# Pointwise layers 2 and 4 as plain float32 matmuls, and the output's bias added at the FIR stage's last eviction

**Trace summary.** The page is one execution under the profiler, slowest core; times in us unless marked ns, Lnnn a source line. Parts: engine busy times, 40 slices in busy tenths (PEclk is TensorE's granted clock), DMA queues, the critical chain, the costliest instruction groups (busy, mean ns, idle before and its releaser), DMA issues.

```text
span 4485.1 us, 132672 instructions
## 1 busy us (share of the span) xinstructions
PE 4117.9 (92%) x49856; PEld 3278.2 (73%) x49856; DVE 3141.9 (70%) x5386; ACT 2486.5 (55%) x3782; POOL 2059.2 (46%) x1621
## 2 busy tenths in 40 slices
PE   5999999999999998999899889898888989898996
PEld 4999999999999985666666666666666666666663
DVE  7778888888888884666566566656666566666667
ACT  2555555555555543466576476575575575565665
POOL 3111111111111113576576566666666666666753
PEclk9999999999999998999999999999999999999996
DMA  1344444444444446453453453453452543543532
GB/s 40 84 122 125 124 126 126 126 124 124 125 124 126 126 118 142 113 127 89 100 130 83 102 126 88 101 128 79 113 125 65 129 103 87 119 106 81 132 89 56
DMA packets 366414, 488.09 MB, mean 109 GB/s; under 512 B 30048, under 2 KB 292448, under 8 KB 341600
## 3 DMA queue, kind: packets, MB, share of 16 engines
q1 hardware_dynamic: 362928, 484.73, 43.8%
q10 hardware_dynamic: 3248, 0.24, 0.0%
HBM read 350.65 MB, written 134.22 MB: 108 GB/s over the span
## 4 chain that ended last, share of the span: by engine, by line
PE 66%; POOL 10%; ACT 9%; issue 9%; DVE 6%; ACTq 0%; POOLq 0%; DMA 0%; DVEq 0%; SPq 0%
PE bank L697 18%; PE bank L868 12%; PE bank L852 10%; PE bank L689 10%; PE bank L682 8%; POOL part L642 5%; POOL split L634 4%; PE bank L909 3%; ACT t_gate L1069 3%; ACT rawc L1024 2%; PE bank L883 2%; ACT t_out L1074 1%; PE bank L885 1%; PE bank L884 1%; ACT part L1051 1%
## 5 line engine op out<-in xcount | busy, mean ns | idle before, releaser
L868 PE MATMUL bank<-split,w_hi 128*128 128x512 f32 x4608 | 1215.9, 409 | 0.5 <-issue 0.5
L987 ACT ACTIVATE res<-bank 128x512 f32<-128x512 f32 x1024 | 556.1, 595 | 804.4 <-PE bank L689 804.4
L868 PEld LDWEIGHTS bank<-split,w_hi 128*128 128x128 f32 x4608 | 841.6, 192 | 170.6 <-issue 0.9
L1436 DVE SCALAR_TENSOR_TENSOR gate<-bank,col_o,t_gate 64x512 f32<-64x512 f32 x512 | 379.4, 743 | 806.7 <-ACT t_gate L1032 802.6
L601 POOL TENSOR_TENSOR res<-res,rawc 128x512 f32<-128x512 f32 x256 | 266.0, 1039 | 1356.0 <-DMA res<-in_x 1154.9
L634 POOL TENSOR_TENSOR split<-rawc,split 64x640 fp32r<-64x640 f32 (+1 forms) x512 | 773.6, 1511 | 225.0 <-DVE split L1425 176.9
L697 PE MATMUL bank<-t_out,res 128*64 128x68 f32 x24576 | 844.5, 225 | 2.5 <-DVE res L1251 2.5
L689 PE MATMUL bank<-t_out,res 64*128 64x134 f32 x8192 | 838.6, 282 | 5.3 <-DVE res L1233 5.3
L1032 ACT ACTIVATE t_gate<-bank,col_o 64x512 f32<-64x512 f32 x512 | 350.5, 685 | 883.6 <-PE bank L868 874.6
L697 PEld LDWEIGHTS bank<-t_out,res 128*64 128x64 f32 x24576 | 771.7, 137 | 68.4 <-DVE res L1251 2.8
L642 POOL TENSOR_TENSOR part<-gate,part 128x512 fp32r<-128x512 f32 x496 | 652.6, 1316 | 334.4 <-ACT part L1043 247.7
(11 more groups left out here) (150 smaller groups left out, 4069.7 us busy)
## 6 DMA issues: line engine op xcount, KB each, us to landing
rawc<-l_out SPq DMA_DIRECT2D x192, 576.0 KB, 7.5
res<-in_x SPq DMA_DIRECT2D x256, 256.0 KB, 3.0
l_out<-res SPq DMA_DIRECT2D x256, 256.0 KB, 2.3
stage<-l_out SPq DMA_DIRECT2D x512, 128.0 KB, 2.9
res<-l_out SPq DMA_DIRECT2D x128, 512.0 KB, 6.9
out_y<-t_out SPq DMA_DIRECT2D x256, 256.0 KB, 3.1
rawc<-l_out SPq DMA_DIRECT2D x64, 544.0 KB, 7.1
stage<-in_L_conv_pw_w ACTq DMA_DIRECT2D x4, 32.0 KB, 3.3
```

What stands on the lines that cost most here:

```text
L868: mm = nc.tensor.matmul(acc[:, :], w_hi[:, t, :], window(slice(0, P), i % 2, t), start=False, stop=(t == 8), skip_group_check=True)
L987: nc.scalar.activation(z[:, par, c, :, :].rearrange("p m u -> p (m u)"), bank[(1, 5)[par] + c][:, :], ACT.Copy, scale=SLOPE).then_inc(z_sc ...
L1436: nc.vector.scalar_tensor_tensor(out=gate[lanes, at * N:(at + 1) * N], in0=CONV_BANKS[i % 4][0:C, :], scalar=col_o[0:C, 2:3], in1=t_gate[: ...
```

**Starting point.**

| | us |
|---|---|
| time, median of 3 (4484.49 to 4501.14) | 4492.56 |
| profiled execution, own time | 4486.92 |
| its span | 4485.1 |
| TensorE matmul busy (92%) | 4117.9 |
| VectorE busy (70%) | 3141.9 |
| ScalarE busy (55%) | 2486.5 |
| GpSimd busy (46%) | 2059.2 |
| L642, GpSimd, low parts of layers 2 and 4, 496 of 1316 ns | 652.6 |
| L1061 and L1043, ScalarE, high parts of layers 4 and 2, 256 each | 161.8, 154.5 |
| L1074, ScalarE, the output's bias, 256 of 723 ns | 184.9 |
| L1244, VectorE, last eviction of the FIR stage, 512 of 418 ns | 214.1 |

**Reference program.**

```python
# layer 0: per image
y = (x + bias) repeated 2x2; y = conv(y, up_filter); y = where(y >= 0, y, 0.2*y) * sqrt(2)
x = mean over 2x2 of conv(y, dn_filter)
# layer 1
y = pw(ln2d(x, ln1_w, ln1_b), pw1_w, pw1_b)        # 64 -> 128 channels
y = dwconv3(y, dw_w, dw_b)
y = simple_gate(y)                                  # y1 * y2, 64 channels
w = sigmoid(pw(mean_hw(y), sca_w, sca_b))
y = pw(y * w, pw2_w, pw2_b)                         # pointwise layer 2
x = x + beta1 * y
y2 = simple_gate(pw(ln2d(x, ln2_w, ln2_b), pw3_w, pw3_b))
return x + beta2 * pw(y2, pw4_w, pw4_b)             # pointwise layer 4
```

**Change tried.** Layers 2 and 4 lose their high and low parts: TensorE reads the float32 weights and data directly, one matmul for each block of 512 columns in place of three. The roundings on ScalarE and the subtractions on GpSimd (in the last tail those of layer 4 on VectorE) go away, with their semaphores. Layer 2 takes its blocks in the order in which the convolution writes them and begins one slot earlier (PW2_AT 1), and LN2 with it; layers 3 and 4 begin in the same slot as before. The output's bias is no longer added to t_out on ScalarE. It is broadcast to all partitions in the preparation, and VectorE adds it to the result of the last FIR step while it evicts it, so l0_out holds it. Four small loads and three VectorE operations are added to the preparation.

```diff
-        PW2_AT = 2
+        PW2_AT = 1
         LN2_AT = PW2_AT + TAIL // 2
-        FFN_AT = LN2_AT + 3
-        LN1_AT = LN2_AT - 1 + TAIL
+        FFN_AT = LN2_AT + 4
+        LN1_AT = FFN_AT + TAIL - 4
...
+            for n, src in enumerate((pw2_b, beta1.rearrange("a c h w -> (a c h w)"), pw4_b,
+                                     beta2.rearrange("a c h w -> (a c h w)"))):
+                sp.dma_start(rows[:, n, :], src.partition_broadcast(P)).then_inc(rows_landed, 16)
...
             def store_out(b, q):
                 slot = q % 2
-                sp.wait_ge(outb_ready, b * TAIL + q * 2 + 2)
+                sp.wait_ge(sum_ready, b * TAIL + q * 2 + 2)
...
-                    k = i - PW2_AT
-                    if tail and k < TAIL // 2 - 2:
-                        for j in (2 * k + 4, 2 * k + 5):
-                            tail_lo(gate[:, j * N:(j + 1) * N], gate_hi_ready, (b - 1) * TAIL + j, j % 4,
-                                    gate_parts)
...
-                    if tail and conv and 0 <= j - 1 < TAIL:
-                        tail_lo(gate2[:, (j - 1) % 2, :], gate2_hi_ready, (b - 1) * TAIL + j - 1,
-                                2 + (j - 1) % 2, gate2_parts)
...
-            def pw2_block(b, j):
-                if j >= 2:
-                    pe.wait_ge(x2_ready, b * TAIL + j - 1)
+            def pw2_block(b, k):
+                j = block_at(k)
+                if k >= 2:
+                    pe.wait_ge(x2_ready, b * TAIL + k - 1)
                 elif not (isinstance(b, int) and b == 0):
-                    pe.wait_ge(sum_ready, b * TAIL - 1 + j)
-                pe.wait_ge(gate_parts, b * TAIL + j + 1)
-                three_terms(bank[3 + j % 2], w2_part, part[:, j % 4, :, :]).then_inc(pw2_done, 1)
+                    pe.wait_ge(sum_ready, b * TAIL - 1 + k)
+                nc.tensor.matmul(bank[3 + k % 2][:, :], wbd2_b[:, :], gate[:, j * N:(j + 1) * N], start=True,
+                                 stop=True).then_inc(pw2_done, 1)
...
                 if j >= 2:
-                    pe.wait_ge(gate2_parts, n - 1)
+                    pe.wait_ge(gate2_ready, n - 1)
                     if j >= 4:
                         pe.wait_ge(sum_ready, n - 3)
-                    three_terms(bank[3 + j % 2], w4_part, part[:, 2 + j % 2, :, :]).then_inc(pw4_done, 1)
+                    nc.tensor.matmul(bank[3 + j % 2][:, :], wbd4[:, :], gate2[:, j % 2, :], start=True,
+                                     stop=True).then_inc(pw4_done, 1)
...
-                    if tail and i == FFN_AT:
+                    if tail and i == LN2_AT + 3:
...
-                nc.scalar.activation(part[:, j % 4, 0, :], gate[:, j * N:(j + 1) * N],
-                                     ACT.Copy).then_inc(gate_hi_ready, 1)
...
-                if j >= 3:
-                    o = j - 3
-                    act.wait_ge(sum_ready, n - 2)
-                    nc.scalar.activation(t_out[:, o // 2 % 2, o % 2, :], t_out[:, o // 2 % 2, o % 2, :],
-                                         ACT.Identity, bias=col[:, OUTB:OUTB + 1]).then_inc(outb_ready, 1)
...
+            dve.wait_ge(rows_landed, 64)
+            prep(nc.vector.tensor_tensor(rows[:, 0, :], rows[:, 0, :], rows[:, 1, :], ALU.mult))
+            prep(nc.vector.tensor_tensor(rows[:, 2, :], rows[:, 2, :], rows[:, 3, :], ALU.mult))
+            prep(nc.vector.tensor_tensor(outb_bc[:, :, :], rows[:, 0, :].unsqueeze(1).to_broadcast([P, B, C]),
+                                         rows[:, 2, :].unsqueeze(1).to_broadcast([P, B, C]), ALU.add))
+            outb_flat = outb_bc[:, :, :].rearrange("p b c -> p (b c)")
+
+            def out_bias(at, n):
+                return outb_flat[:, bass.ds(at, n)].unsqueeze(2).to_broadcast([P, n, W])
...
-                    nc.vector.tensor_copy(y[:, slot, pos:pos + 2, :].rearrange("p m w -> p (m w)"),
-                                          bank[4][:, 0:2 * W]).then_inc(y_ready, 1)
+                    nc.vector.tensor_tensor(y[:, slot, pos:pos + 2, :],
+                                            bank[4][:, 0:2 * W].rearrange("p (m w) -> p m w", w=W),
+                                            out_bias(h * 2, 2), ALU.add).then_inc(y_ready, 1)
...
                 if tail and half == 0:
-                    dve.wait_ge(gate_parts, (b - 1) * TAIL + at + 1)
+                    dve.wait_ge(pw2_done, (b - 1) * TAIL + i + 1)
...
                 if not (isinstance(b, int) and b == 0 and j < 2):
-                    dve.wait_ge(gate2_parts, n - 1)
+                    dve.wait_ge(pw4_done, n - 1)
...
-                        dve.wait_ge(w2_ready, 3 * b - 2)
-                        nc.vector.tensor_copy(w2_part[:, 0, :], wbd2_b[:, :]).then_inc(w2_ready, 1)
-                        dve.wait_ge(w2_ready, 3 * b - 1)
-                        nc.vector.tensor_tensor(w2_part[:, 1, :], wbd2_b[:, :], w2_part[:, 0, :],
-                                                ALU.subtract).then_inc(w2_ready, 1)
```

More of the change, by code:

```diff
@@ L100, in build @@
         t_out = sb("t_out", [P, 2, 2, N])
-        part = sb("part", [P, 4, 2, N], F32R)
+        part = sb("part", [P, 2, 2, N], F32R)
         tapped = gate[:, PAIRS * BAND:PAIRS * BAND + 9 * P].rearrange("p (t o) -> p t o", t=9)
@@ L169, in build @@
         wsca = sb("wsca", [P, P])
-        w2_part = sb("w2_part", [P, 2, P], F32R)
         w3_part = sb("w3_part", [P, 2, P], F32R)
-        w4_part = sb("w4_part", [P, 2, P], F32R)
         col = sb("col", [P, 16])
-        LN1W, LN1B, SCAB, PW2B, LN2W, LN2B, PW3B1, PW3B2, PW4B, BETA1, BETA2, OUTB = range(12)
+        LN1W, LN1B, SCAB, LN2W, LN2B, PW3B1, PW3B2, BETA1, BETA2 = range(9)
+        rows = sb("rows", [P, 4, C])
+        outb_bc = sb("outb_bc", [P, B, C])
         col_o = sb("col_o", [P, 4])
@@ L259, in build @@
         w2_ready = sem("w2_ready")
-        gate_hi_ready = sem("gate_hi_ready")
-        gate_parts = sem("gate_parts")
         x2_hi_ready = sem("x2_hi_ready")
         x2_parts = sem("x2_parts")
-        gate2_hi_ready = sem("gate2_hi_ready")
-        gate2_parts = sem("gate2_parts")
         pw2_done = sem("pw2_done")
@@ L275, in build @@
         sum_ready = sem("sum_ready")
-        outb_ready = sem("outb_ready")
+        rows_landed = sem("rows_landed")
         out_stored = [sem(f"out_stored{i}") for i in range(2)]
@@ L637, in split_lo, with x2_lo @@
                 pool.wait_ge(split_done, q * len(PIECES) + piece + 1)
[L639 to L644, removed]
+            def x2_lo(b, j):
+                n = b * TAIL + j
+                pool.wait_ge(x2_hi_ready, n + 1)
+                pool.tensor_tensor(part[:, j % 2, 1, :], res[:, j * N:(j + 1) * N], part[:, j % 2, 0, :],
+                                   ALU.subtract).then_inc(x2_parts, 1)
+                pool.wait_ge(x2_parts, n + 1)
             for piece in range(len(PIECES)):
@@ L650, in batch @@
                 for i in range(SLOTS):
-                    k = i - PW2_AT
-                    if tail and k < TAIL // 2 - 2:
-                        for j in (2 * k + 4, 2 * k + 5):
-                            tail_lo(gate[:, j * N:(j + 1) * N], gate_hi_ready, (b - 1) * TAIL + j, j % 4,
-                                    gate_parts)
[L656 to L659, removed]
+                    if tail and 0 <= i - FFN_AT + 1 < TAIL:
+                        x2_lo(b - 1, i - FFN_AT + 1)
                     following = (b, i // BLOCKS + 1) if i < SPLIT_AT else (b + 1, 0)
@@ L935, in batch @@
                         if i == PW2_AT:
-                            pe.wait_ge(w2_ready, 3 * b)
+                            pe.wait_ge(w2_ready, b)
                         for j in range(2):
                             pw2_block(b - 1, 2 * (i - PW2_AT) + j)
-                    if isinstance(b, int) and b == 1 and i == PW2_AT:
+                    if isinstance(b, int) and b == 1 and i == PW2_AT + 1:
                         swap_first(1, EARLY, B)
@@ L966, in _ @@
             col_load(SCAB, sca_b.rearrange("(c a) -> c a", a=1))
-            col_load(PW2B, pw2_b.rearrange("(c a) -> c a", a=1))
             col_load(LN2W, ln2_w.rearrange(vec4))
@@ L971, in _ @@
             col_load(PW3B2, pw3_b.rearrange("(c a) -> c a", a=1), C)
-            col_load(PW4B, pw4_b.rearrange("(c a) -> c a", a=1))
             col_load(BETA1, beta1.rearrange(vec4))
@@ L1037, in sqrt_var @@
                 nc.scalar.activation(lnt[:, 4:5], lnt[:, 3:4], ACT.Sqrt).then_inc(std_ready, 1)
-            def gate_hi(b, j):
-                if j >= 4:
-                    act.wait_ge(pw2_done, b * TAIL + j - 3)
-                nc.scalar.activation(part[:, j % 4, 0, :], gate[:, j * N:(j + 1) * N],
-                                     ACT.Copy).then_inc(gate_hi_ready, 1)
             def x2_hi(b, j):
-                act.wait_ge(x2_ready, b * TAIL + (TAIL if j < 2 else j + 1))
+                act.wait_ge(x2_ready, b * TAIL + TAIL)
                 if j >= 2:
@@ L1055, in ffn_block @@
                 n = b * TAIL + j
```

(50 more changed lines are left out.)

**Effect.** Change in run time: -4.2%.

The changed kernel takes 4303.45 us (median of 4, 4296.18 to 4311.5), the kernel before 4489.9 us (4484.49 to 4501.14) beside it. The ratio is 0.9582, with an interval of 0.9556 to 0.9608: 4.2% faster. The profiled execution has a span of 4294.2 us, 190.9 us less than before, and a mean granted clock of 0.986.

The account below looks back on a forecast made before the run. TensorE was taken to bound the block and FIR stages. Per batch 155.7 + 5.8 - 4 + 5, about 162 us, gave 180 us over fifteen batches; with 15 for the tail, 4492 - 195 + 3 is 4300; predicted 4290, range 4225 to 4365.

Parts of the forecast that it names:

- The main mechanism: Block stage: TensorE is the limit and waits on GpSimd's low parts of layers 2 and 4; about 12 us less per batch.
- Waits per batch: Block stage: 18.1 us of TensorE waits per batch, about 5 expected to stay, at attention weights and LN2.
- Price on TensorE: Layers 2 and 4: plain float32 costs 0.18 us more for each of 32 blocks, 5.8 us per batch.
- The clock: Block stage: about 4 us per batch of lowered TensorE clock given back.
- Last tail: Last tail, with ScalarE and VectorE roundings in its chain: an estimated 15 us gained.
- FIR stage and preparation: FIR stage: 0 for the eviction's added operand; preparation: 3 us more for its greater length.

**Why the prediction was right.**

The forecast was 4290 us in a range of 4225 to 4365; the kernel took 4303 us, 0.9582 of the time before. Its sum in detail gave 4300. The main mechanism was right, but that the sum came so close is in part luck. The forecast's own terms add up to 162.5 us per batch, 11.3 less than before, which it rounded to 12 and took as 180 us for 15 batches; they gave 168.5. The last tail gave 17.4 where it had 15, and the part ahead of the first tail was 5.0 us shorter where it had 3 us more, and this part varies by as much from trace to trace. A term for the bias, which cost 34 us, is not in the sum.

**Main cause.** TensorE bounds the stage of the 16 batches, and before the change it stood still there for 16.9 us in each batch, 4.4 after. The largest two waits, 129 of 232 us over a stretch of 2330, were both made by the low parts of layers 2 and 4, which GpSimd subtracted in program order: a low part could only be made once TensorE had freed its buffer, and the pieces of the next chunk's split stood behind it. With nothing changed but the order of layer 2's low parts and the pieces in GpSimd's queue, the old kernel went from 4489 to 4390 us, and the waits for the chunk from 67.0 to 0.2 us. With the float32 layers and without the move of the bias it went to 4270 us. That kernel also begins layer 2 a slot earlier; no run tried the earlier start by itself, so its share in the gain is not known.

**It was not the amount of GpSimd's work.** With 32 subtractions per batch put back on GpSimd that wait for nothing and are waited for by nothing, the changed kernel took 4305 us, as without them.

**Waits per batch.** The forecast had 18.1 us of waits, of which 5 would stay. By the trace it was 16.9 before and 4.4 after. The two after are those it named, the attention weights that scale layer 2 (43.7 us over 2330) and LN2 (20.2 us), but the first did not stay, it is new: before, layer 2 began a slot later, and the trace has no wait for them. The forecast put the waits down to the low parts. Beside their 129 us there were 54.9 at LN2 and the weights of layer 3, and 47.7 at the start of the batches, where TensorE jumped back and its code was fetched. Both shrank for reasons that it did not give: the first fits the order of work, as layer 2 and LN2 begin a slot earlier and layers 3 and 4 do not, and the second went with the shorter program (below).

**Price on TensorE.** A plain float32 matmul of 512 columns was put at 0.88 us against 0.70 for three terms, from the pace of short float32 matmuls in the FIR stage. It takes 0.86: 5.1 us per batch where 5.8 were forecast.

**The clock.** 4 us per batch of lowered clock were to come back. The batch became 11.2 us shorter; 12.5 us of waits less and 5.1 us of price leave 3.8 us for the clock as a remainder. Read directly, TensorE was at its lower clock level for 157 us of the 15 batches before and for 68 after; at half speed that is an estimated 3.0 us per batch given back. The lowered clock after a wait is seen directly: eighteen matmuls took 3.76 us behind a wait of 2.39 us and take 2.33 without one.

**Last tail.** 15 us were estimated, 17.4 measured. The estimate named the roundings in its chain. The clock has a part too: TensorE's granted clock there went from 0.64 to 0.90 with a tail that waits less.

**FIR stage and preparation.** The forecast of no cost for the added operand was right: the eviction took 418 ns before and 417 after. The 3 us for the longer preparation cannot be seen: the first convolution began at 1702.5 to 1706.7 us in three kernels with the short preparation, and at 1699.1 to 1706.4 us in six with the long one.

**The step that was missing.** The forecast took the bias as work taken off ScalarE, with no effect of its own. It has one, and its sign depends on the rest. Moved alone in the old kernel, the bias saved 69 us. A part of it fits the order of ScalarE's work, in which the additions stood ahead of roundings on which GpSimd's low parts waited (TensorE's waits for low parts fell from 62.1 to 36.7 us over 2330); another part is a shorter stillness of TensorE at the start of the batches (47.7 to 23.0 us), whose cause is open. Moved on top of the float32 layers it cost 34 us: 4303 against 4270 us with the float32 layers and the bias on ScalarE. The cause lies in when SyncE issues its transfers. Without ScalarE's addition the last output store and the last residual load of a batch are issued before VectorE jumps back to the start of its loop, and VectorE then stands still for 5.8 us and not 2.9; the scaled weights of layer 2 come late, and TensorE waits for 3.4 to 3.7 us at each of the twelve jumps and runs on at a lowered clock. The price is nearly all in the clock: the two kernels have about the same sum of waits (63.9 and 60.5 us over 2330), and the same matmuls of the 15 batches take 25.8 us longer. Holding just these two transfers until VectorE's last instruction of the batch brought the changed kernel from 4303 to 4246 us. That the order of the transfers decides it is shown. That the fetch of VectorE's code stands behind them is the likely reading: an 8 KB instruction packet, by its times VectorE's, begins 3.5 to 3.8 us after the start of VectorE's last instruction in the changed kernel and 1.1 to 1.2 us after it with the two transfers held, and VectorE goes on within 2.0 us of the packet's end in both. What holds the packet back on its way is not seen. The Trainium skill, Runtime: NRT & Kernel Launch, section Instruction fetch mechanics, says that a taken branch whose target is out of the window forces a fetch before execution can go on; the 2.9 us of stillness that remain at every jump agree with it, and how much a busy DMA queue adds is what the runs here show.

**The rival that fell late.** TensorE's program fetched its code all through the loop before (143 packets of 16 KB in the run) and hardly in the changed kernel (34). The wait of 3.5 us at each batch's start looked like the cost of that. With 32 empty instructions per batch the packets were back (142) and so was a wait, but the kernel took 4287 us, 16 less and not more: the weights of layer 2 are not ready at that time anyway, and a wait ahead of them is taken from the wait for them. The 16 us are the clock's: with the same waits in sum, cut into shorter ones on average, the same matmuls took 20.6 us less in the 15 batches. Whether the fetch would cost time in a kernel whose layer 2 weights are ready was not run. The same page and section of the Trainium skill give TensorE room for 2048 instructions in a queue filled in blocks of 256. A limit that 32 instructions cross is seen here too, but not at that number: the trace counts 1630 of TensorE's instruction records in a pass of the loop without the packets and 1662 in one with them.

**What to carry to other kernels.**

Before an engine is called too busy, look at what stands behind what in its queue: the same GpSimd work cost 99 us more or less by its order, and nothing at all when it waited for no one. When work is taken off an engine that also paced the stores and loads, look at when the transfers are now issued, above all around the jump of a loop; here an earlier load made the kernel slower, and one wait in SyncE's queue was worth 58 us. Look at how the waits of TensorE are cut as well as at their sum: the clock made 26 us of difference between two kernels with about the same sum. Two changes that came together should be run apart, as their parts gave -219 and -69 us alone and -186 together.

**What the runs showed of the hardware.**

- At the jump back of a loop of some 160 us VectorE was still for 2.9 to 3.2 us, and for 5.7 to 6.0 us when 768 KB of transfers had been issued just ahead (twelve jumps each, with the transfers held and without).
- 32 empty instructions per loop pass, 1662 instruction records in place of 1630, brought TensorE's instruction packets from 34 to 142 in a run.
- A kernel in which TensorE waits twelve times for 3.4 to 3.7 us spent 68 us of 15 batches at the lower clock level (1.2 GHz); one with nearly the same sum of waits, none of them over 1.5 us, spent 7 us there.
- A VectorE instruction that starts while a GpSimd subtraction runs can take much longer: from 1830 to 4160 us the scaling of a 128x128 weight tile took 342 ns on average before and 1335 ns in the changed kernel, where it starts just behind the start of a GpSimd piece; with the transfers held it starts near that piece's end and took 510 ns. The Trainium skill, GPSIMD Engine Reference, section Specifications, says that GpSimd shares its SBUF interfaces with VectorE, with contention for VectorE instructions in a 2-port mode or with two SBUF inputs. These durations fit, but the traces do not show in which mode the scaling ran, and no run here tested it by itself.
